# The float16 copy of g is made by ScalarE, and VectorE makes the low half of h before the low half of g

## What was changed

ScalarE makes the float16 copy of g (gg, high half) after hh of the same step and ahead of the attention and of the eviction of y. It waits for VectorE's eviction of d (`d_read`). VectorE then does hl of chunk s directly after the eviction of d, and the low half of g after that, once ScalarE's copy is there. The eviction of d now also waits for the low half of g of the step before.

```diff
@@ ScalarE, after hh
+                        if has(r2, a, s, 1):
+                            other = (CH * a + s - 1) % 2
+                            dw = widths[(s - 1) % CH]
+                            dt, dq = -(-dw // P), min(P, dw)
+                            act.wait_ge(d_read, g)
+
+                            wait_from(act, cov_done, g - 2)
+                            nc.scalar.activation(gg[0:dq, other, 0:dt, 0:P], g32[0:dq, 0:dt],
+                                                 ACT.Copy).then_inc(gh_done, 1)
@@ VectorE
                             dve.wait_ge(d_done, g)
+
+                            wait_from(dve, g_split, g - 1)
                             nc.vector.scalar_tensor_tensor(out=g32[0:dq, 0:dt], in0=d_ps[0:dq, 1 - par, 0:dt],
                                                            scalar=1.0 / LIFT, in1=nb[0:dq, 0:dt], op0=ALU.mult,
                                                            op1=ALU.max).then_inc(d_read, 1)
-                            dve.wait_ge(d_read, g)
-
-                            wait_from(dve, cov_done, g - 2)
-                            nc.vector.tensor_copy(gg[0:dq, 1 - par, 0:dt, 0:P], g32[0:dq, 0:dt]).then_inc(gh_done, 1)
+                        if exists(r2, a):
+                            w = widths[s]
+
+                            dve.wait_ge(hh_done, g + 1)
+                            nc.vector.tensor_tensor(hl[:, par, :, 0:w], h32[:, par, :, 0:w], hh[:, par, :, 0:w],
+                                                    ALU.subtract).then_inc(h_split, 1)
+                        if has(r2, a, s, 1):
                             dve.wait_ge(gh_done, g)
                             nc.vector.tensor_tensor(gg[0:dq, 1 - par, 0:dt, P:2 * P], g32[0:dq, 0:dt],
                                                     gg[0:dq, 1 - par, 0:dt, 0:P], ALU.subtract).then_inc(g_split, 1)
-                        if exists(r2, a):
-                            w = widths[s]
-
-                            dve.wait_ge(hh_done, g + 1)
-                            nc.vector.tensor_tensor(hl[:, par, :, 0:w], h32[:, par, :, 0:w], hh[:, par, :, 0:w],
-                                                    ALU.subtract).then_inc(h_split, 1)
```

More of the change, by code:

```diff
@@ L949, in phase @@
                                                            op1=ALU.max).then_inc(d_read, 1)
-                            dve.wait_ge(d_read, g)
-                            wait_from(dve, cov_done, g - 2)
-                            nc.vector.tensor_copy(gg[0:dq, 1 - par, 0:dt, 0:P], g32[0:dq, 0:dt]).then_inc(gh_done, 1)
-                            dve.wait_ge(gh_done, g)
-                            nc.vector.tensor_tensor(gg[0:dq, 1 - par, 0:dt, P:2 * P], g32[0:dq, 0:dt],
-                                                    gg[0:dq, 1 - par, 0:dt, 0:P], ALU.subtract).then_inc(g_split, 1)
                         if exists(r2, a):
@@ L962, in phase @@
                                                     ALU.subtract).then_inc(h_split, 1)
+                        if has(r2, a, s, 1):
+                            dve.wait_ge(gh_done, g)
+                            nc.vector.tensor_tensor(gg[0:dq, 1 - par, 0:dt, P:2 * P], g32[0:dq, 0:dt],
+                                                    gg[0:dq, 1 - par, 0:dt, 0:P], ALU.subtract).then_inc(g_split, 1)
                         if s == 2 and exists(r2, a, back=1):
```

## What the kernel has to compute

```python
# layer 0
p = clip(u.T @ (relu(x) - mean), -clampVal, clampVal)
q = round((p - min) * 255 / (max - min))             # over the whole batch
x1 = u @ dequant(q) - mean_of_it + mean
# layer 1, for each sample
h = relu(bn(w_conv1 @ x1))                           # 256 x 3136
d = relu(bn(w_dr @ h + b_dr))                        # 128 x 3136, the "g" of the kernel
xc = d - mean(d, over pixels)
cov = xc @ xc.T / 3136                               # 128 x 128
r = einsum('cjh,ch->cj', w_row, bn(cov)) + b_row
y = x1 * sigmoid(w_fc @ r + b_fc)                    # out
```

## Where the time went without the edit

| what | value |
|---|---|
| median of 3 runs | 2007.59 us (2001.63 to 2007.89) |
| profiled execution | 2002.28 us, span 2000.3 us |
| PE, DVE, ACT busy | 84%, 74%, 71% of the span |
| PE matmul L816 (d), idle before, over the span | 10.4 us, released by DVE hl L961 |
| DVE g L947, in 1200 to 1950 us, idle before | 135.3 us, 132.5 of it released by PE d_ps L816 |
| ACT att L880, in 1200 to 1950 us, idle before | 63.6 us, released by PE ch_ps L844 |

### Profiler output for the unedited kernel

The page is one execution under the profiler, slowest core; times in us unless marked ns, Lnnn a source line. Parts: engine busy times, 40 slices in busy tenths (PEclk is TensorE's granted clock), DMA queues, the critical chain, the costliest instruction groups (busy, mean ns, idle before and its releaser), DMA issues.

```text
span 2000.3 us, 39033 instructions
## 1 busy us (share of the span) xinstructions
PE 1683.9 (84%) x13394; PEld 1317.5 (66%) x13394; DVE 1471.1 (74%) x2633; ACT 1425.2 (71%) x2046; POOL 460.3 (23%) x135
## 2 busy tenths in 40 slices
PE   8999999999942000059999999999999999999998
PEld 8999999999931000036666666666666666666664
DVE  6888888888865443358878787777778787777774
ACT  6777777777755775646777777777777777777776
POOL 7888888888810000000000000000000000000000
PEclk9999999999965555579999999999999999999999
DMA  9999989989968999920423223242423223242414
GB/s 333 374 350 336 372 313 371 369 313 377 371 280 339 391 424 424 423 84 17 161 81 140 100 108 132 80 161 80 161 80 142 99 111 130 80 161 80 161 66 194
DMA packets 95806, 438.60 MB, mean 219 GB/s; under 512 B 8480, under 2 KB 9632, under 8 KB 80672
## 3 DMA queue, kind: packets, MB, share of 16 engines
q1 hardware_dynamic: 95776, 438.21, 57.1%
HBM read 219.82 MB, written 218.37 MB: 219 GB/s over the span
## 4 chain that ended last, share of the span: by engine, by line
PE 50%; DVE 5%; issue 1%; ACT 0%; DMA 0%; DVEq 0%
PE y_ps L836 15%; PE z_ps L786 14%; PE d_ps L816 14%; PE cov_ps L800 4%; DVE hl L961 2%; DVE g L947 1%; DVE gg L953 1%; PE ch_ps L844 1%; PE ch_ps L826 0%; DVE gg L955 0%; PE ch_ps L827 0%; DMA q<-q_scratch 0%; PE cov_ps L803 0%; ACT yo L895 0%; DVEq L989 0%
## 5 line engine op out<-in xcount | busy, mean ns | idle before, releaser
L268 POOL TENSOR_TENSOR xl<-xs,xh 128x1568 fp32r<-128x1568 f32 x128 | 459.4, 3590 | 97.2 <-ACT xh L228 97.2
L895 ACT ACTIVATE yo<-y_ps,att_cy 128x512 f32<-128x512 f32 (+2 forms) x448 | 313.9, 723 | 138.8 <-PE y_ps L836 128.0
L867 ACT ACTIVATE h<-z_ps,sb_h 128x512 f32<-128x512 f32 (+2 forms) x448 | 277.1, 634 | 73.5 <-PE z_ps L786 63.6
L786 PE MATMUL z_ps<-qr,wh 128*128 128x512 f16 (+2 forms) x896 | 314.4, 354 | 1.4 <-DVE qr L913 1.4
L836 PE MATMUL y_ps<-qr,udh 128*128 128x512 f16 (+2 forms) x896 | 313.5, 353 | 2.3 <-ACT yo L895 1.8
L786 PE MATMUL z_ps<-qr,wl 128*128 128x512 f16 (+2 forms) x896 | 314.2, 354 | 0.0
L836 PE MATMUL y_ps<-qr,udl 128*128 128x512 f16 (+2 forms) x896 | 313.0, 352 | 0.0
L228 ACT ACTIVATE xh<-xs 128x1568 fp32r<-128x1568 f32 x128 | 194.2, 1517 | 140.1 <-PE pp L285 140.0
L816 PE MATMUL d_ps<-vh,hh 128*128 128x128 f16 (+1 forms) x1600 | 282.3, 220 | 10.4 <-DVE hl L961 10.4
L947 DVE SCALAR_TENSOR_TENSOR g<-d_ps,late 128x512 f32<-128x512 f32 (+1 forms) x224 | 141.9, 634 | 198.6 <-PE d_ps L816 194.8
L816 PE MATMUL d_ps<-vh,hl 128*128 128x128 f16 (+1 forms) x1600 | 281.0, 219 | 0.0
(11 more groups left out here) (158 smaller groups left out, 2716.1 us busy)
## 6 DMA issues: line engine op xcount, KB each, us to landing
xs<-in_x_dram SPq DMA_DIRECT2D x128, 784.0 KB, 6.8
out_dram<-yo SPq DMA_DIRECT2D x31, 3136.0 KB, 9.2
pt<-p_scratch SPq DMA_DIRECT2D x56, 1568.0 KB, 11.0
p_scratch<-po_low SPq DMA_DIRECT2D x56, 784.0 KB, 7.8
p_scratch<-late SPq DMA_DIRECT2D x56, 784.0 KB, 7.8
q<-q_scratch SPq DMA_DIRECT2D x32, 784.0 KB, 5.0
q_scratch<-qt SPq DMA_DIRECT2D x28, 784.0 KB, 11.4
q_scratch<-q_res SPq DMA_DIRECT2D x8, 392.0 KB, 11.9
```

What stands on the lines that cost most here:

```text
L268: nc.gpsimd.tensor_tensor(xl[:, k % 2], xs[:, k], xh[:, k % 2].bitcast(F32), ALU.subtract).then_inc(split_done, 1)
L786: last = nc.tensor.matmul(z_ps[:, m, 0:w], part[:, k, m * P:(m + 1) * P], qr[:, a, k, columns(s)], start=k == 0 and part is wh, stop=k == ...
L867: nc.scalar.activation(h32[:, par, m, 0:w], z_ps[:, m, 0:w], ACT.Relu, bias=sb_h[:, m:m + 1]).then_inc(z_read, 1)
L895: nc.scalar.activation(yo[:, slot, m, columns(c)], y_ps[:, m, 0:widths[c]], ACT.Identity, scale=att_cy[:, m, 0:1], bias=att_cy[:, m, 1:2]) ...
```

## Measured

Change in run time: +0.6%.

The changed kernel takes 2016.91 us (median of 7 runs, 2013.35 to 2021.54). The kernel before, run beside it, takes 2002.82 us (7 runs, 2001.63 to 2008.58; the 2007.59 us at the top is the median of the first three of them). The measured ratio is 1.006, with a 95% interval of 1.0042 to 1.0077 (it is not the quotient of the two medians, which is 1.007): the change makes the kernel about 0.6% slower. The profiled spans are 2015.2 us after and 2000.3 us before.

What follows compares the result with a forecast made beforehand. The prediction took TensorE to set the pace, with VectorE and ScalarE mostly waiting. It added 10.5 us for step 5, and nothing for step 3 or ScalarE's copy, to 2007.6: about 2018 us; it predicted 2016, range 2004 to 2028.

Steps and rivals of the forecast that it cites:

- TensorE sets the pace: Whole span: TensorE runs almost without a gap; one regular hole before d at step 3, about 0.33 us per sample, 10.4 us.
- At step 3 the hole moves from d to the covariance: Step 3: g's low half ends at 1508.12, covariance ready at 1507.88; d starts at about 1508.7 again, gain nothing.
- At step 5 a new hole opens: Step 5: g's low half ends at 1518.33, covariance started at 1518.03; 0.3 to 0.35 us per sample, about 10.5 us.
- ScalarE's copy costs nothing: ScalarE's new copy, 0.5 to 0.6 us, falls in its waits for y or delays evictions needed a step later; nothing added.
- The strongest way to the other side: No new hole at step 5; at step 3 g's low half ends 0.3 us sooner, closing the hole: about 1998 us.
- The time: Whole kernel: 2016 us predicted, 2004 to 2028; chances 0.13 for faster, 0.22 for the same, 0.65 for slower.

## Review

### Why the prediction was right, and where it was off

The main cause: the change makes one new hole on TensorE per sample. At step 5 (steps are counted by VectorE) ScalarE is late, since at step 4 it waits for TensorE's logits and then makes the attention vector and two evictions of y; its float16 copy of h (hh) ends only when TensorE begins the z matmuls that stand ahead of the covariance. VectorE's low half of h (hl) needs hh, and by the new order the low half of g, which the covariance needs, stands behind hl. The stretch on TensorE from the first z matmul to the first covariance matmul goes from 1.09 to 1.53 us there, 0.44 us in each of 32 samples, 14 us. With the change made at step 5 alone the kernel took 2016.53 us against 2004.06, nearly the whole cost; with it made at every step but that one, 2000.71 us; and with ScalarE's wait for the logits left out of the changed kernel (the attention then comes from a constant), 1999.9 us against 2004.14.

- *TensorE sets the pace, and its only regular hole was 0.33 us before d at step 3.* Right. Three stretches on TensorE changed by more than 0.02 us: z to covariance at step 5 (0.44 us longer), z to covariance at step 3 (0.30 longer) and covariance to d at step 3 (0.32 shorter). They account for the 0.42 us by which a sample grew, from 34.60 to 35.02, while VectorE's busy time fell by 126 us and bought nothing. By the Trainium skill, Perfetto Trace Analysis, section Optimization Strategy, one looks for the gaps of the engine that one optimises and then for the semaphore behind each. The trace agrees as to the semaphore, the low half of g in 44 waits of the covariance in 22 samples.
- *At step 3 the hole moves from d to the covariance and is worth nothing.* Right, to 0.02 us. The forecast had the low half of g end 1.54 us after the first z matmul (1508.12 less 1506.58); it did so at 1.54 us (1481.36 less 1479.82).
- *At step 5 a new hole opens, since the low half of g waits behind hl and hl behind hh.* Right in place and mechanism; the size is the term that was off. The forecast had 0.30 to 0.35 us; measured are 0.38 and 0.50 us in turn, mean 0.44. The sample that it was worked out from is of the kind whose hh ends 0.07 us after the first z matmul. For it the end of the low half was forecast at 1518.33, 1.55 us after the first z matmul at 1516.78; measured in a sample of that kind, 1.53 us (1526.48 less 1524.95). What was wrong was the point it was compared with: the covariance's start was read from the chain of waits as 1518.03, and the timeline has it at 1517.87. The chain begins a piece where the one before it ends by the profile, and the last z matmul, started at 1517.73, lasts 0.30 us there, to 1518.03; the covariance's first matmul starts 0.16 us ahead of that end. At step 3 the forecast had taken the start from the timeline. With 1517.87 the same sum gives 0.46 us per sample, 14.7 us in all, where 10.5 was forecast and 14.1 measured. Even so it comes near the mean partly by luck: it leaves out the other kind of sample, whose hh ends 0.04 us before the first z matmul and whose hole is 0.38 us, and the 0.05 us from the end of the low half to the covariance's start. By the Trainium skill, Perfetto Trace Analysis, section Tensor Engine Instruction, a matmul's end in the profile is computed and its start observed; no run here times an end otherwise, but the starts gave stretches that mostly repeat to 0.01 us.
- *ScalarE's copy costs nothing.* Right, and tested: the copy alone, into a tile that nobody reads, took 2003.88 us against 2004.06, a ratio of 0.9987 (0.9975 to 0.9998). ScalarE waited for y 87.5 us in a window of 750 us before, and that wait took the copy in. hh of step 5 ends at the same point of the sample, to 0.01 us, with and without the copies.
- *The strongest way to the other side: no new hole at step 5, and the hole of step 3 closes, about 1998 us.* It didn't happen. Two kernels without the hole at step 5, the one with the old order kept there and the one without the wait for the logits, took 2000.71 and 1999.9 us. That is near the figure by luck: the 1998 us are 9.6 us off a start of 2007.6, while those kernels were 3.4 and 4.2 us faster than the kernel before. At step 3 z to d stayed at 2.16 us in both, so that hole had moved and not closed.
- *The time.* 2016 us was forecast (the sum gave 2018.1, and the 2 us between them have no reason given) and 2016.91 measured, closer than the sum deserves: the sum started from 2007.59 us, the median of three runs, and seven put the kernel before at 2002.82, 4.8 us lower, while the hole was sized 3.6 us too small. The two nearly cancel. Whoever checks the method should check the difference, 10.5 against 14.1 us.

Where two engines' orders meet, busy time says little: VectorE's new order with nothing added on ScalarE took 2045.22 us against 2004.06, slower still, though no engine had more work. It put hl ahead of the low half of g with the cast still on VectorE, and the covariance then waited at steps 1, 3 and 5 (0.24, 0.44 and 0.44 us more per sample).

### What to carry to other kernels

When two products of one engine feed the same consumer, look at the order in which the consumer takes them first; here a swap against that order only moved the hole from one to the other (2.18 and 2.16 us from z to d). It then costs wherever the one that now goes first has to wait for a third engine, so look for the step in which that input is latest (here the one behind the attention), not at the average step: the same change with one step of seven left in the old order costs nothing. And measure holes on a matmul engine from first start to first start of neighbouring groups: the page's idle time before the covariance group was 8.9 us in 1200 to 1950 us, while the stretches ahead of it had grown by 0.44 + 0.30 us in each of 22 samples, 16 us. A z matmul's end by the profile lies about 0.16 us behind the start of the next matmul, and that much of a hole does not show as idle time: the holes of 0.38 and 0.50 us above are printed as 0.22 and 0.34.

### What the runs showed of the hardware

The cast of g to float16 on VectorE takes longer for 384 elements than for 512. Groups of VectorE by form, kernel before, 1200 to 1950 us (busy, mean ns):

```profile
L953 DVE CAST gg<-g 128x512 f16<-128x512 f32 x86 | 36.7, 427 | 3.9
L953 DVE CAST gg<-g 128x384 f16<-128x384 f32 x66 | 36.5, 553 | 3.2
```

The two-input subtraction of the same shapes is shorter for the smaller one, 693 and 558 ns. The cast writes four rows of 128 in the one case and three in the other, with gaps between the rows, and reads one run without gaps. The Trainium skill, VectorE: DVE Perf Modes, section Mode 2×_2P, says that a copy within SBUF with a single source goes at two elements per cycle if the outermost dimension is even in source and destination, or odd and equal in both. Taken as the kernel writes it, three rows in both, the narrow cast should then be the fast kind too, and the trace does not show that. It fits if the source counts as one run of 384: 553 ns is near the 558 ns of the subtraction of 384 elements, which has two sources, and 427 ns is 62% of the 693 ns for 512. No run here varied the number of rows by itself, so that reading is not shown.

On ScalarE the same copy takes 631 ns for 512 elements and 517 for 384. So the move lengthened the copy of the wide chunks by 0.2 us, which ScalarE's waits hid, and shortened that of the narrow ones a little.

The attention on ScalarE starts 0.54 us after the first matmul of the logits in one sample and 0.63 in the next, through the steady samples, before the change and after it. The difference passes down ScalarE's fixed order to hh of step 5, and after the change on to the covariance: that is the alternation of the new hole between 0.38 and 0.50 us. With the wait for the logits left out, hh ends within 0.02 us of the same point in all samples but the last. Why the start comes at two distances is open.
